# A fused attention and expert layer: order of loads, of work on VectorE, and of the last additions

## What was changed

The loads of w_q move from ScalarE's queue to SyncE's, behind a wait for the weights of K and V, and the load of the fourth x chunk comes after them. The norm's copy out of PSUM moves from ScalarE to VectorE. VectorE divides the heads before the row maximum in steps 1 and 3 of a window. The routing is cut into pieces and spread from tile 14 to 16. In the last stage the bias is added inside the PSUM bank, the product with g reads the bank, the bank is released by the product, VectorE adds x for the last tile, and six of the sixteen loads of x are issued between the loads of g.

```diff
-            for ch in range(4):
+            for ch in range(3):
                 load_x(ch)
+            E.wait_ge(s_cg, 64)
+            for i in range(4):
+                E.dma_start(out=wq_raw[i].rearrange("p (b d) -> p b d", b=4),
+                            in_=wq[(i % 2) * 512:(i % 2) * 512 + 512, (i // 2) * 512:(i // 2) * 512 + 512].rearrange(
+                                "(b p) d -> p b d", p=128)).then_inc(s_wr[i], 16)
+            load_x(3)
...
-            for t in range(NT):
+            for t in range(10):
                 if t % 4 == 0:
                     E.wait_ge(s_z, 16 + t // 4)
                 load_xt(t)
...
             for t in range(NT):
                 load_gt(t)
+                if t == 4:
+                    E.wait_ge(s_z, 19)
+                if 4 <= t < 10:
+                    load_xt(t + 6)
...
-            for t in range(NT):
+            for t in range(NT - 1):
                 E.wait_ge(s_cm, t + 1)
                 E.wait_ge(s_xt[t], 16)
                 E.tensor_tensor(out=y_t[t % 4], in0=y_t[t % 4], in1=x_t[t], op=ALU.add).then_inc(s_sum, 1)
...
                 if t >= 4:
-                    E.wait_ge(s_cb, t - 3)
+                    E.wait_ge(s_cm, t - 3)
...
-                if T == 15 and s == 1:
+                if T == 15 and s == 0:
                     ranks()
-                if T == 15 and s == 6:
+                if T == 16 and s == 1:
                     table()
...
+            def ln_out(ch):
+                n = piece["x", ch]
+                E.wait_ge(s_tr, n + 1)
+                E.tensor_copy(out=xnT[ch % 2], in_=psT[:, bank(n):bank(n) + 1024]).then_inc(s_tb[n % 2], 1)
...
+            def route_rows_hot(h):
+                E.tensor_tensor(out=Pm.rearrange("p (t s) -> p t s", t=NT)[:, 8 * h:8 * h + 8],
+                                in0=slot[:, 8 * h:8 * h + 8].unsqueeze(2).broadcast_to([128, 8, 128]),
+                                in1=iot.unsqueeze(1).broadcast_to([128, 8, 128]), op=ALU.is_equal)
...
+                E.tensor_tensor(out=sums[t % 4], in0=sums[t % 4], in1=bo_b, op=ALU.add).then_inc(s_cb, 1)
+                E.wait_ge(s_cb, t + 1)
+                E.wait_ge(s_gt[t], 16)
                 if t >= 4:
                     E.wait_ge(s_y[t % 4], 16 * (t // 4))
-                E.tensor_tensor(out=y_t[t % 4], in0=sums[t % 4], in1=bo_b, op=ALU.add).then_inc(s_cb, 1)
-                E.wait_ge(s_cb, t + 1)
-                E.wait_ge(s_gt[t], 16)
-                E.tensor_tensor(out=y_t[t % 4], in0=y_t[t % 4], in1=g_t[t], op=ALU.mult).then_inc(s_cm, 1)
+                E.tensor_tensor(out=y_t[t % 4], in0=sums[t % 4], in1=g_t[t], op=ALU.mult).then_inc(s_cm, 1)
+                if t == NT - 1:
+                    E.wait_ge(s_cm, NT)
+                    E.wait_ge(s_xt[t], 16)
+                    E.tensor_tensor(out=y_t[t % 4], in0=y_t[t % 4], in1=x_t[t], op=ALU.add).then_inc(s_last, 1)
...
+                if i == 1 and 0 <= u - 2 < NW:
+                    heads_out(u - 2, 0)
+                if i == 3 and 0 <= u - 2 < NW:
+                    heads_out(u - 2, 1)
                 if 0 <= u < NW:
                     row_max(u, i)
-                if i == 1 and 0 <= u - 2 < NW:
-                    heads_out(u - 2, 0)
+                if s == 0 and 0 <= T + 3 < NCH:
+                    ln_out(T + 3)
                 if i == 1 and 0 <= u - 1 < NW:
                     probs_out(u - 1)
-                if i == 3 and 0 <= u - 2 < NW:
-                    heads_out(u - 2, 1)
                 if s == 2 and 3 <= T + 4 < NCH:
                     ln_stats(T + 4)
+                if T == 14 and s == 2:
+                    route_choose()
+                if T == 14 and s == 4:
+                    route_choose_first()
                 if T == 14 and s == 7:
-                    route_choose()
+                    route_choose_last()
+                if T == 15 and s == 1:
+                    route_chunks()
                 if T == 15 and s == 2:
-                    route_chunks()
+                    route_firsts()
                 if T == 15 and s == 3:
                     route_ranks()
                 if T == 15 and s == 4:
                     route_slots()
                 if T == 15 and s == 5:
+                    route_rows_hot(0)
+                if T == 15 and s == 6:
+                    route_rows_hot(1)
+                if T == 15 and s == 7:
+                    route_chunk_hot()
+                if T == 16 and s == 0:
+                    route_numbers()
+                if T == 16 and s == 1:
                     route_experts()
-                if T == 15 and s == 7:
+                if T == 16 and s == 2:
                     route_rows()
...
             E.dma_start(out=c_f[:], in_=consts_f).then_inc(s_ca, 16)
-            for i in range(4):
-                E.dma_start(out=wq_raw[i].rearrange("p (b d) -> p b d", b=4),
-                            in_=wq[(i % 2) * 512:(i % 2) * 512 + 512, (i // 2) * 512:(i // 2) * 512 + 512].rearrange(
-                                "(b p) d -> p b d", p=128)).then_inc(s_wr[i], 16)
...
-            def ln_out(ch):
-                n = piece["x", ch]
-                E.wait_ge(s_tr, n + 1)
-                E.copy(out=xnT[ch % 2], in_=psT[:, bank(n):bank(n) + 1024]).then_inc(s_tb[n % 2], 1)
...
-                if s == 0 and 0 <= T + 3 < NCH:
-                    ln_out(T + 3)
...
             for t in range(NT):
-                E.wait_ge(s_sum, t + 1)
+                if t == NT - 1:
+                    E.wait_ge(s_last, 1)
+                else:
+                    E.wait_ge(s_sum, t + 1)
                 E.dma_start(out=y[t * 128:(t + 1) * 128, :], in_=y_t[t % 4]).then_inc(s_y[t % 4], 16)
```

More of the change, by code:

```diff
@@ L193, in build_program @@
         s_sum = sem("s_sum")
+        s_last = sem("s_last")
         s_y = [sem(f"s_y{i}") for i in range(4)]
@@ L637, in route_choose, with route_choose_first @@
                 E.reduce_max(top, te(G[:]), axis=AX)
+            def route_choose_first():
                 E.drain()
@@ L642, in route_choose, with route_choose_last @@
                                 op=ALU.mult)
+            def route_choose_last():
                 E.drain()
@@ L656, in route_chunks, with route_firsts @@
                 E.reduce_sum(nch, ck, axis=AX)
+            def route_firsts():
                 E.drain()
@@ L676, in route_ranks @@
                 E.reduce_sum(base, te(wgt), axis=AX)
+                E.drain()
             def route_slots():
@@ L688, in route_slots, with route_chunk_hot, route_numbers @@
                 E.drain()
-                cm = Cm.rearrange("p (t k c) -> p t k c", k=2, c=24)
+            cm = Cm.rearrange("p (t k c) -> p t k c", k=2, c=24)
+            def route_rows_hot(h):
+                E.tensor_tensor(out=Pm.rearrange("p (t s) -> p t s", t=NT)[:, 8 * h:8 * h + 8],
+                                in0=slot[:, 8 * h:8 * h + 8].unsqueeze(2).broadcast_to([128, 8, 128]),
+                                in1=iot.unsqueeze(1).broadcast_to([128, 8, 128]), op=ALU.is_equal)
+            def route_chunk_hot():
                 E.tensor_tensor(out=cm[:, :, 0, :], in0=chk.unsqueeze(2).broadcast_to([128, NT, 24]),
                                 in1=rt[:, 40:64].unsqueeze(1).broadcast_to([128, NT, 24]), op=ALU.is_equal)
-                E.tensor_tensor(out=Pm.rearrange("p (t s) -> p t s", t=NT), in0=slot.unsqueeze(2).broadcast_to([128, NT, 128]),
-                                in1=iot.unsqueeze(1).broadcast_to([128, NT, 128]), op=ALU.is_equal)
                 E.drain()
                 E.tensor_scalar(out=cm[:, :, 1, :], in0=cm[:, :, 0, :], scalar1=rt[:, 80:81], scalar2=None, op0=ALU.mult)
+            def route_numbers():
                 E.drain()
```

## The computation

```python
xn = layernorm(x)                                   # x: (2, 8192, 1024)
q, k, v = xn @ Wq + bq, xn @ Wk + bk, xn @ Wv + bv  # 16 query heads, 2 KV heads of 64
s = softmax(q @ k_window) @ v_window                # 256 keys around each query, no scale
s = s @ Wo + bo
chosen = argmax(xn @ gate_w.T)                      # one of 8 experts for each row
g = silu(xn + xn @ expert_w[chosen].T)
x = x + s * g
```

## The kernel as it stood

| | |
|---|---|
| time, median of 3 | 491.23 us (490.85 to 491.52) |
| profiled execution, its own time | 494.16 us |
| its span, slowest core | 492.3 us |
| busy: PE, DVE, ACT, POOL | 74%, 60%, 45%, 37% |
| busy in 160 to 200 us: PE, DVE, ACT of 40 us | 32.25, 31.73, 32.94 us |
| first K projection; first scores | 39.99; 58.87 us |
| cast of a quarter of w_q: DVE; ACT | 1.23; 1.91 us |
| norm's copy on ACT; copy of the same size in the experts' stage on DVE | 1.02; 0.69 us |
| division of the heads on DVE: reciprocal and product | 0.17 + 0.42 us |
| VectorE's two comparisons and two products for the routing table | 292.37 to 296.16 us |
| first matmul of the experts; their last add on DVE | 313.57; 412.59 us |
| 16 matmuls of the output projection, in the first tiles | 3.46 us from tile to tile |
| first product with g; end of GpSimd's last addition | 429.21; 487.60 us |

### Its profile

One profiled execution on the slowest core, in us unless ns is written; L12 is line 12 of the kernel. 1 busy time (PEld: TensorE's weight loads), 2 busy tenths in 40 slices (PEclk: granted clock), 3 DMA queues, 4 the chain that ended last, 5 costly groups with the idle time before them and its releaser, 6 DMA issues.

```text
span 492.3 us, 11700 instructions; the slowest of 8 cores (477.4 to 492.3 us)
## 1 busy us (share of the span) xinstructions
PE 361.9 (74%) x3994; PEld 244.9 (50%) x3994; DVE 296.4 (60%) x496; ACT 221.7 (45%) x453; POOL 180.8 (37%) x133
## 2 busy tenths in 40 slices
PE   0005696888888778887777855799999879999930
PEld 0004575667676667676665634455555334444410
DVE  2302266687777787777786686344444332199993
ACT  0203378777787887788886644032222112000000
POOL 2000444054541345443244202156664202166664
PEclk9999889899998999999999966799999899999985
DMA  8960009849497694959868193448965999794433
GB/s 223 291 180 6 23 24 147 155 99 175 99 180 140 126 203 94 164 128 157 167 103 137 23 153 81 133 131 181 205 181 106 204 248 332 223 360 164 162 137 128
DMA packets 47111, 75.94 MB, mean 154 GB/s; under 512 B 22096, under 2 KB 22224, under 8 KB 47056
## 3 DMA queue, kind: packets, MB, share of 16 engines
q0 software_dynamic: 15296, 31.48, 36.3%
q1 hardware_dynamic: 27056, 30.94, 23.4%
q10 hardware_dynamic: 4704, 12.78, 7.0%
HBM read 71.80 MB, written 18.61 MB: 184 GB/s over the span
## 4 chain that ended last, share of the span: by engine, by line
PE 38%; issue 18%; DMA 17%; DVE 16%; ACT 6%; DVEq 2%; POOL 1%; POOLq 1%; ACTq 0%; SPq 0%
PE psA L512 11%; PE psB L403 11%; DMA edge<-edge_r 7%; DMA g_d<-PP,QX 7%; PE psP L434 4%; DVE nmx L608 3%; DVE W L746 3%; ACT QX L828 3%; DVE QX L599 3%; PE psA L417 2%; DVE OT L625 2%; PE psB L386 2%; PE psB L456 2%; PE psB L383 2%; PE psP L487 2%
## 5 line engine op out<-in xcount | busy, mean ns | idle before, releaser
L850 ACT ACTIVATE PP<-psA,nmx 128x288 bf16<-128x288 f32 x256 | 114.4, 503 | 46.0 <-DVE nmx L608 42.4
L608 DVE TENSOR_REDUCE nmx<-psA 128x2 f32<-128x576 f32 x128 | 95.9, 753 | 44.9 <-PE psA L422 43.7
L289 POOL TENSOR_SCALAR QX<-X,stats,rstd 128x1024 bf16<-128x1024 f32 x14 | 52.9, 3779 | 124.5 <-PE psP L434 95.9
L512 PE MATMUL psA<-W,QX 128*128 x368 | 87.0, 392 | 0.5 <-DVE QX L730 0.5
L403 PE MATMUL psB<-QX,W 128*128 128x128 bf16 x1024 | 70.4, 224 | 8.0 <-DVE QX L599 5.2
L403 PEld LDWEIGHTS psB<-QX,W 128*128 128x128 bf16 x1024 | 61.6, 100 | 9.9 <-issue 9.9
L860 ACT COPY PP<-psP 128x768 bf16<-128x768 bf16 x64 | 51.1, 799 | 19.6 <-PE psP L434 18.7
L434 PE MATMUL psP<-c_bf,PP 128*128 128x128 bf16 x576 | 51.4, 229 | 9.5 <-ACT QX L828 7.9
L512 PEld LDWEIGHTS psA<-W,QX 128*128 128x128 bf16 x368 | 36.2, 101 | 41.8 <-issue 5.8
L456 PE MATMUL psB<-KV,PP 128*128 128x65 bf16 x384 | 34.8, 198 | 23.9 <-DVE OT L625 19.8
L417 PE MATMUL psA<-KV,QX 64*128 64x288 bf16 x256 | 39.0, 301 | 14.8 <-ACT PP L850 14.6
(11 more groups left out here) (106 smaller groups left out, 503.5 us busy)
## 6 DMA issues: line engine op xcount, KB each, us to landing
W<-expert_t POOLq DMA_DIRECT2D x8, 2048.0 KB, 20.7
W<-x_halo SPq DMA_DIRECT2D x20, 512.0 KB, 24.1
y<-W ACTq DMA_DIRECT2D x16, 512.0 KB, 2.7
X<-x_halo SPq DMA_DIRECT2D x14, 512.0 KB, 8.4
W<-wq ACTq DMA_DIRECT2D x4, 1024.0 KB, 29.1
xn_d<-QX SPq DMA_DIRECT2D x16, 256.0 KB, 6.4
W<-g_d SPq DMA_DIRECT2D x16, 256.0 KB, 8.5
PP<-wo POOLq DMA_DIRECT2D x8, 256.0 KB
```

Of the source, the lines that this page charges most:

```text
L289: E.tensor_scalar(out=xnbf[ch % 2], in0=x_ch[ch], scalar1=stats2[:, (ch % 2) * 2:(ch % 2) * 2 + 1], scalar2=rstd[:, ch % 2:ch % 2 + 1], op ...
L512: ins = E.matmul(z[:, half * 512:half * 512 + 512], xT[c % 2][:, hb * 128:(hb + 1) * 128], w, start=(hb == 0), stop=(hb == HB - 1))
L608: E.reduce_max(nmx[:, (k % 4) * 2:(k % 4) * 2 + 2], psA[:, at:at + 1024].rearrange("p (a b) -> p a b", a=2)[:, :, 0:288], axis=AX, negate= ...
L850: ins = E.activation(out=P[w % 2][:, g * 1152 + i * 288:g * 1152 + (i + 1) * 288], in_=psA[:, at + g * 512:at + g * 512 + 288], func=AF.Ex ...
```

## Measured

Run time went down by 6.6%.

| | before | changed |
|---|---|---|
| time, median (lowest to highest) | 491.38 us (490.85 to 492.11) | 459.63 us (455.53 to 461.43) |
| ratio to before, 95% interval | 1 | 0.9341 (0.9275 to 0.9407) |
| span of the profiled execution | 492.3 us | 457.2 us |

The kernel became 31.75 us faster. Some runs of a kernel are longer than its fastest by over 1.5%, in part at a lower granted clock; medians and ratios leave them out. To see where, the traces were cut at the same instructions on all eight cores; each number is the mean over the cores, in us. "Copy" and "division" stand for the kernels of experiments 3 and 2, "product" and "x" for those of 1 and 4.

The account below looks back on a forecast made before the run. The prediction saw four stretches with different limits: start, attention, routing and, carrying most of the gain, the end. It summed 491 - 5 - 2 - 2 - 20 = 462 us and predicted 463 us, 8 in 10 between 452 and 478.

Parts of the forecast that it names:

- The step on the last stage: Last stage: product from PSUM, TensorE setting the pace, x loads moved, scatters and g about 8 us sooner; minus 20 us.
- The step on attention: Attention tiles: earlier divisions save part of TensorE's 19.8 us idle, ScalarE loses a copy, row maxima start later; minus 2 us.
- The strongest way to slower: Attention: row maxima late by the copy and four divisions per tile cost up to 50 us, about 514 us; slower 0.04.
- The step on the start: Start: K and V weights first, w_q some 3 us sooner, ScalarE's 1.9 us casts off the chain; minus 5 us.
- The step on the routing: Routing: splitting it frees VectorE's burst at 292.4 to 296.2, but row numbers come later; minus 2 us.

Follow-up runs that it names:

- experiments 3 and 2: In that order: changed kernel with the norm's copy back on ScalarE, 450.72 us; changed kernel with the heads' division behind the row maximum again, 470.58 us.
- 1 and 4: In that order: changed kernel with the last stage's old bias addition and product, 471.34 us; changed kernel with all sixteen x loads in the experts' stage, 467.45 us.

## Looking back

### Why the prediction was right, and where it was not

The forecast was 463 us and the time 459.63 us, 31.75 us under the kernel before. The main cause is VectorE's order and operands in two places of about equal weight. In the last stage the product with g reads PSUM and no longer stands still behind GpSimd's additions: with the old product put back the last stage took 9.8 us more (67.81 against 58.02 us) and the kernel lost 2.2% of the time before. In attention the heads are divided before the next row maximum: with that order alone put back attention took 218.68 instead of 209.26 us, and the kernel lost 1.7%. The rest are the loads of x behind the scatters (5.0 us, with them put back) and the start (8.2 us), where no run put the old order of the loads back. Of the last stage's 16.1 us, 1.3 are left over the 9.8 and 5.0; the last addition of x, now on VectorE, was not tested by itself.

The step on the last stage was right in its mechanism. It said that the product, with both inputs in SBUF, stands still while GpSimd runs, would take 1.2 us from PSUM, and that TensorE would then set the pace at 3.46 us. It took 1.22 to 1.23 us beside GpSimd's addition, and TensorE had no gap on the slowest core from its first output tile to its last. In the kernel with the old product the same instruction took 1.23 us where GpSimd was idle and 2.34 where it was adding. In the kernel before, over all cores, the 120 products that met a GpSimd addition ended 1.08 to 1.09 us behind it, and the 8 that met none took 1.22 to 1.23 us. The Trainium skill states this in "SBUF — State Buffer", section "Who interferes with whom": a VectorE instruction with two SBUF inputs contends with a GpSimd instruction that reads SBUF, and one with at most one such input, outside the two-port modes, does not. It adds that the order of issue decides which of the two is blocked. The traces agree: GpSimd's addition always began first, and the product was the one that waited. The size was a little too large: 20 us were counted, 16.1 gained. The step said that g would come about 8 us sooner; measured from the experts' last add to the first product it was 15.74 - 9.00 = 6.7 us. With the loads of x put back it was 14.84, 5.8 us later than in the changed kernel, and the last stage lost 5.0 us, for TensorE waits for the first products only once its four banks are full. ScalarE's waits on scatters, which the step put at about 10 us in all, come to 20.6 us in the kernel before from 394 us on (5.76, 5.19, 2.11 and 7.50 us).

The step on attention was mis-sized: minus 2 us, measured minus 10.6. It set the earlier division against later row maxima as if every delay of a row maximum cost time. But VectorE had idled 44.9 us before row maxima in the kernel before, waiting for scores. With the old order put back into the changed kernel it idled 37.1 us there, with the new order 13.1: divisions put into that idle time cost little. TensorE works in order, and its wait for the division (28.0 us with the old order, 10.9 with the new) held back everything behind it, the scores too. So ScalarE's wait for row maxima did not grow by the new order, it fell from 59.4 to 52.3 us. The strongest way to slower that the prediction named, up to 50 us lost to late row maxima, did not come, for the same reason. The copy's move, which the step also counted, is worth nothing in attention: with the copy back on ScalarE it took 208.97 us.

The step on the start was right that the first K projection still waits for w_q, as the copy stands behind VectorE's casts: TensorE was released by that copy at 35.31 us. It counted minus 5 us, and the gain to the first scores was 4.3 us on the slowest core (58.87 to 54.61) and 8.2 on the mean of the cores. Its terms were w_q some 3 us sooner and ScalarE's 1.9 us casts off the chain. On the mean of the cores the last cast of w_q on VectorE began 6.2 us sooner (32.2 instead of 38.4) and the first K projection 4.4 (34.3 instead of 38.7); from there to the first scores it took 16.3 us instead of 20.0, as ScalarE's two casts of 1.9 us no longer stand before the norm's copies. What the step did not say is how much the copy's place costs: with the copy on ScalarE the first K projection began at 16.36, the first scores came another 10.2 us sooner, and the kernel took 0.9127 of the time before instead of 0.9341.

The step on the routing, minus 2 us for cutting VectorE's burst into pieces, was wrong: from the last addition to Q to the experts it is 29.53 us before and 29.74 after, and with the old lumps put back the stretch from tile 13 to the experts took as long (58.67 against 58.86 us, one run). The burst was cut up, but that bought no time; why is open.

So the total came out in part because errors cancelled: on the mean of the cores attention brought 8.6 us more and the start 3.2 more than was counted, the last stage 3.9 and the routing 2.2 less. The mean core gained 34.3 us, the time, which is that of the slowest core, 31.75.

### What to carry to other kernels

Before a short operation is put behind a long one on an in-order engine, ask which other in-order engine stands still for it; an operation that frees a bank goes first where the engine that does it has idle time later. Look at the operands' places when an instruction takes about twice its usual time beside GpSimd: one input left in PSUM made it independent of GpSimd here. And moving work to a less busy engine also moves it behind everything that this engine waits for: one copy behind a cast gave back 10.2 of the 18.4 us that the new order of the loads had won at the start.

### What was not expected of the hardware

With the old product GpSimd's addition took the same time, 2.34 to 2.37 us, whether VectorE's product was held up by it or not. GpSimd had always begun first, and all of the wait fell on VectorE. And the addition of the bias inside the PSUM bank, read and written there, took 1.22 us, as long as with its output in SBUF (1.21 us).
